# Graph network, two edge passes: three buffers for rows fetched by hand, in bodies of 16 groups, with byte offsets

## Chip, cores and metric

One core of one Trainium2 chip. The metric is the device time of one execution in microseconds (us), median of three runs. TensorE, VectorE, ScalarE, GpSimd and SyncE are PE, DVE, ACT, POOL and SP in the profile.

## What is computed

A graph of 12500 nodes with 128 features and 400000 edges, sorted by their target node. A relational layer and a message layer follow each other, each with a residual and a normalisation:

```python
hr = jnp.einsum('ni,rio->rno', feature, weight)          # 3 relations
msg = hr[rel_type, src] * norm[:, None]
h = jax.nn.relu(segment_sum(msg, dst))
x = _layernorm(x + h)

msg_in = jnp.concatenate([x[src], x[dst], edge_features], axis=-1)
messages = silu(msg_in @ W1 + b1) @ W2 + b2
aggregated = segment_sum(messages, dst) / clip(count, 1)
gate = sigmoid([x, aggregated] @ Wg + bg);  transform = tanh([x, aggregated] @ Wt + bt)
x = _layernorm(x + layernorm(gate * x + (1 - gate) * transform) * gamma + beta)
```

All of it is float32.

## The kernel before

Five phases run one after the other. The table phase (L145 to L294) multiplies all nodes by the three weights and stores the table `hr` in DRAM, 3 rows for each node. The relational phase is pass one over the edges. The node phase normalises and stores the table `hs`. The message phase is pass two over the edges. The update phase does gates and the last normalisations.

**Tiles and groups.** A tile is 128 edges, a group 8 tiles. There are 391 groups, in a hardware loop of 48 bodies of 8 groups (`STEPS`), and 7 groups behind it (`in_bodies`, L62). Both passes have to fetch one table row of 512 bytes for each edge. POOL does it with one indirect DMA per tile (L355 in pass one, L782 in pass two), into a ring of four group buffers `G`.

**Pass one.** For each group VectorE builds a one-hot matrix of targets (L426), TensorE multiplies it with the fetched rows into one block of 128 nodes (L501), and VectorE adds the block to `HU` (L435). A group whose edges lie in two blocks repeats this for the second (`S_x`, L441). VectorE counts its finished steps in `step_done`; POOL may gather group g once group g-3's step is done, and that step includes the sum of group g-4.

**Pass two.** TensorE multiplies the edge data (L992) and the targets' features (L998), VectorE adds the gathered rows (L964), ScalarE applies SiLU (L845), TensorE aggregates (L1004). SP loads the edge data and the targets of group g once group g-4 has been added (L815 to L818).

**Rows by hand.** The last two tiles of group 7 of each body are not gathered by POOL. The queues of SP and ACT fetch them row by row (`by_row`, L97): one register load brings 16 to 28 row numbers from SBUF (L100), then one DMA per row of 512 bytes goes out (L104). The rows land in a buffer `GH` of two tiles, one of each queue, which is free again (`hand_free`) once VectorE has added the group's sum. In pass one SP takes 128 rows per body in loads of 16, and ACT 64 rows in each half of a body, behind its fetch of the edges' numbers for the next half, which waits for VectorE's step (L388, L389). In pass two SP takes 128 rows in five of its eight steps (`SP_SHARES`), behind the loads of edge data; ACT takes 64 in six steps (`ACT_SHARES`), behind SiLU; POOL gathers the other 64 of that tile with an indirect DMA of half height (L789). At the start of pass one VectorE turns all source and type numbers of these rows into row numbers of `hr`, in one operation on one partition (L456).

Of the kernel before, what the change touches and what calls it, by code (L numbers as in the profile page):

```python
# [22 lines left out]
I32 = mybir.dt.int32  # L23
BF16 = mybir.dt.bfloat16
# [24 lines left out]
HALVES = -(-GROUPS // HALF)  # L49
EPAD = GROUPS * GE  # L50
# [4 lines left out]
UW = D + 1  # L55
BANK = 512
# [3 lines left out]
def ds(i, n=1):  # L60
    return bass.ds(i, n)
# [16 lines left out]
def by_hand(i, s):  # L78

    return s == STEPS - 1 and i is not BODIES  # L80


def tiles_of(i, s, by_hand_too=0):

    if by_hand(i, s):
        return GROUP - BY_HAND + by_hand_too
    return LAST_TILES if is_last(i, s) else GROUP


def landed(i, s, by_hand_too=0):  # L90


    per_body = STEPS // RING * GROUP - (BY_HAND - by_hand_too if s % RING == RING - 1 else 0)
    return 16 * (per_body * i + GROUP * (s // RING) + tiles_of(i, s, by_hand_too))


def by_row(nc, eng, engine, table, idx, rows, to, done):  # L97
# [16 lines left out]
class Build:  # L114


    def __init__(self, nc, stack):
        self.nc, self.stack = nc, stack
# [4 lines left out]
    def sem(self, name):  # L123
        return self.stack.enter_context(self.nc.semaphore(name))
# [12 lines left out]
def phase_tables(nc, keep, xT, w0, dst_tiles, hr):  # L137
# [4 lines left out]
    with ExitStack() as stack:  # L142
# [4 lines left out]
        dst_i = b.sb("dst_i", [P, TILES], I32)  # L147
        ext = b.sb("ext", [P, 2, GROUPS])
# [11 lines left out]
        dst_loaded = b.sem("dst_loaded")  # L160
        xT_loaded = [b.sem(f"xT_loaded{i}") for i in range(2)]
# [76 lines left out]
        def _(dve):  # L238
# [8 lines left out]

            def ranges():
# [34 lines left out]
            with dve.Fori(0, CHUNKS // 2) as i:  # L283
# [7 lines left out]
                with dve.If(i == 1):  # L291
                    extremes()
                with dve.If(i == CHUNKS // 4):
                    ranges()  # L294


def phase_relational(nc, keep, meta, wts, hand, hr, update_weights):
# [5 lines left out]
    with ExitStack() as stack:  # L303
# [47 lines left out]
        def _(pool):  # L351
            def gather(s, tiles):
                for u in range(tiles):
# [3 lines left out]
                        in_offset=bass.IndirectOffsetOnAxis(ap=idx[s // HALF][:, col:col + 1], axis=0),  # L357
                    ).then_inc(gathered[s % RING], 16)

            def step(i, s, g):  # L360
                if s % HALF == 0:
                    pool.wait_ge(idx_ready, 2 * i + s // HALF + 1)

                wait_apart(pool, step_done, g + 3, passed)
                gather(s, tiles_of(i, s))
# [4 lines left out]
        def _(sp):  # L370
            sp.dma_start(hand_src[:, :], hand[0:1, 0:BY_HAND * BODIES * P]).then_inc(hand_loaded, 16)
            sp.dma_start(hand_typ[:, :], hand[1:2, 0:BY_HAND * BODIES * P]).then_inc(hand_loaded, 16)
# [5 lines left out]
            sp.wait_ge(hand_ready, 1)  # L378
            with sp.Fori(0, BODIES) as i:
                wait_apart(sp, hand_free, i + 1, passed)  # L380
                for r in range(0, P, 16):
                    by_row(nc, sp, mybir.EngineType.SP, hr, hand_idx[0:1, ds(2 * i * P + r, 16)], range(r, r + 16),
                           GH[:, 0:P], hand_sp)

        @block.scalar
        def _(act):
# [5 lines left out]
            act.wait_ge(hand_ready, 1)  # L392
            act.wait_ge(folded, 2)
            nc.scalar.activation(keep["w2b"][:, :], fold_ps[:, 0:2 * D], ACT.Copy)
            nc.scalar.activation(whole[:, 0, :], fold_ps[0:1, 2 * D:4 * D], ACT.Copy).then_inc(b2b_ready, 1)
            def step(i, s, g):
                m = s // HALF
                if s % HALF == 0 and not (i is BODIES and m == 1):
                    act.wait_ge(step_done, RING + 1 + g + 1)
                    load(2 * i + m + 1, 1 - m)  # L400
                if s % HALF == 0 and i is not BODIES:
                    if m == 0:
                        wait_apart(act, hand_free, i + 1, passed)
                    for r in range(m * P // 2, (m + 1) * P // 2, 16):
                        by_row(nc, act, mybir.EngineType.Activation, hr, hand_idx[0:1, ds((2 * i + 1) * P + r, 16)],
                               range(r, r + 16), GH[:, P:2 * P], hand_act)

            in_bodies(act, step)

# [1029 lines left out]
```

## Time and profile before

| | us |
|---|---|
| median of three runs | 8119.03 (8116.29 to 8122.98) |
| the profiled execution: device time | 8122.93 |
| its span, first to last instruction | 8121.1 |
| POOL busy | 5939.2 (73%) |
| TensorE busy (matmuls) | 4790.3 (59%) |
| VectorE busy | 3718.8 (46%) |
| ScalarE busy | 666.1 (8%) |
| granted TensorE clock, mean | 0.761 of full speed |

Busy times don't contain the work of sequencers: issuing a DMA, loading registers, waiting. So the rows by hand show up in no engine's busy time; they are in the timelines of the queues, as SPq and ACTq. An indirect DMA of POOL does count as busy while it writes its descriptors. The rows below read "what was written <- what was read", `x` with a number is a count, and the brackets or the column behind the bar tell what the engine waited for. "issue" is waiting that no recorded event ends.

### The profile page before, as it was taken

Reading aid. Unit: us, or ns where it says so; the run is one execution under the profiler, and the core shown is the slowest. Engines: PE = TensorE matmul, PEld = TensorE weight load, DVE = VectorE, ACT = ScalarE, POOL = GpSimd, SP = SyncE. Lnnn points to the kernel's source line nnn. Section 1 sums busy time; section 2 is a strip of 40 time slices with the busy share of each in tenths; the row PEclk is TensorE's granted clock in tenths of the full one; section 3 lists DMA queues with packets and bytes.
Section 4 is the critical chain, followed back from the end, with each engine's and each line's share of the span. In section 5 each row is a group of like instructions: output and inputs, shape, how many; then the busy total and the mean of one; then the engine's idle time right before and its main releaser. Section 6 shows DMA issues by size and latency. Waiting matters only on the chain. (4 is left out here: it accounts for less than half of the span.)

```text
span 8121.1 us, 169772 instructions
## 1 busy us (share of the span) xinstructions
PE 4790.3 (59%) x27831; PEld 4375.5 (54%) x27832; DVE 3718.8 (46%) x8514; ACT 666.1 (8%) x776; POOL 5939.2 (73%) x6202
## 2 busy tenths in 40 slices
PE   5334444444444444444566777777777777777777
PEld 3333333334444444444566666666666676777764
DVE  4333333434444444444544444444444455555557
ACT  1000000000000000000111111111111111111115
POOL 4777777777777777777277777777777777777776
PEclk7566556666666666666788888888888898989988
DMA  4222222222222222222544444444444444444442
GB/s 164 57 57 57 57 57 57 57 57 57 57 57 57 57 57 57 57 58 56 158 131 139 131 140 132 135 141 129 141 129 141 138 132 140 131 137 129 141 128 82
DMA packets 446938, 811.13 MB, mean 100 GB/s; under 512 B 176709, under 2 KB 237222, under 8 KB 443974
## 3 DMA queue, kind: packets, MB, share of 16 engines
q0 software_dynamic: 195392, 398.98, 19.1%
q1 hardware_dynamic: 157942, 342.43, 12.5%
q10 hardware_dynamic: 92562, 61.01, 2.5%
q14 instruction: 1022, 8.37, 0.3%
q8 instruction: 20, 0.33, 0.0%
HBM read 756.89 MB, written 44.98 MB: 99 GB/s over the span
## 5 line engine op out<-in xcount | busy, mean ns | idle before, releaser
L355 POOL DMA_INDIRECT G<-hr,idx x3029 | 2871.9, 948 | 979.3 <-issue 955.3
L782 POOL DMA_INDIRECT mG<-hs,mmeta_sb x3029 | 2858.9, 944 | 951.6 <-issue 915.8
L501 PE MATMUL ps<-G,S 128*128 128x128 f32 x6064 | 1267.8, 394 | 1776.5 <-DMA G<-hr,idx 1374.2
L501 PEld LDWEIGHTS ps<-G,S 128*128 128x128 f32 x6064 | 1191.5, 301 | 1844.4 <-issue 1096.6
L998 PE MATMUL ps<-Hd,ST 128*128 x6256 | 1021.9, 330 | 961.1 <-DVE ST L881 955.7
L998 PEld LDWEIGHTS ps<-Hd,ST 128*128 128x128 f32 x6256 | 936.5, 237 | 1118.0 <-issue 1118.0
L426 DVE TENSOR_SCALAR S<-ps,rel,w_sb 128x128 f32<-128x128 f32 x3128 | 1033.3, 407 | 14.3
L964 DVE TENSOR_TENSOR pre<-ps,mG 128x1024 f32<-128x1024 f32 (+1 forms) x391 | 465.6, 1191 | 1194.7 <-DMA mG<-hs,mmeta_sb 987.8
L1004 PE MATMUL ps<-A,mS 128*128 128x129 f32 x6256 | 819.7, 287 | 0.2 <-ACT A L845 0.2
L1004 PEld LDWEIGHTS ps<-A,mS 128*128 128x128 f32 x6256 | 795.8, 205 | 0.4 <-ACT A L845 0.4
L992 PE MATMUL ps<-w1e_sb,ea 128*128 128x256 f32 x3128 | 755.2, 385 | 53.6 <-DMA ea<-in_edges 51.0
L435 DVE TENSOR_TENSOR HU<-HU,ps 128x128 f32 x391 | 113.1, 289 | 1302.5 <-PE ps L501 1164.4
L845 ACT ACTIVATE A<-pre 128x1024 f32<-128x1024 f32 x391 | 413.6, 1058 | 3370.3 <-DVE pre L964 3330.3
L881 DVE TENSOR_TENSOR ST<-dst_all,ps 128x1024 f32<-128x1024 int32 x391 | 476.4, 1218 | 356.3 <-issue 287.6
L992 PEld LDWEIGHTS ps<-w1e_sb,ea 128*128 128x128 f32 x3128 | 571.0, 193 | 123.1 <-issue 39.8
L501 PE MATMUL ps<-G,S_x 128*128 128x128 f32 x1492 | 348.2, 426 | 369.3 <-DVE S_x L426 354.5
L501 PEld LDWEIGHTS ps<-G,S_x 128*128 128x128 f32 x1492 | 321.2, 327 | 395.9 <-DVE S_x L426 379.9
L877 DVE TENSOR_TENSOR mS<-ps,mrel 128x1024 f32<-128x1024 f32 x391 | 478.9, 1225 | 13.4
L687 ACT ACT_TABLE_LOAD x7 | 9.0, 1283 | 3798.3 <-PEq L303 3793.0
L422 DVE TENSOR_SCALAR rel<-dstf,neg_kb 128x8 f32<-128x8 f32 x391 | 103.7, 265 | 470.8 <-issue 470.8
L426 DVE TENSOR_SCALAR S_x<-ps,rel_x,w_sb 128x128 f32<-128x128 f32 x776 | 256.3, 407 | 3.6
L998 PE MATMUL ps<-Hd,ST_x 128*128 x1552 | 212.2, 296 | 0.0
(130 smaller groups left out, 2676.1 us busy)
## 6 DMA issues: line engine op xcount, KB each, us to landing
dst_all<-in_dst_row SPq DMA_DIRECT2D x391, 512.0 KB
ea<-in_edges SPq DMA_DIRECT2D x391, 256.0 KB
GH<-hr SPq DMA_DIRECT2D x6144, 0.5 KB
GH<-hr ACTq DMA_DIRECT2D x6144, 0.5 KB
mGH<-hs SPq DMA_DIRECT2D x6144, 0.5 KB
mGH<-hs ACTq DMA_DIRECT2D x3072, 0.5 KB
G<-hr,idx POOLq DMA_INDIRECT x3029
mG<-hs,mmeta_sb POOLq DMA_INDIRECT x3029
```

What stands on the lines that cost most here:

```text
L355: nc.gpsimd.indirect_dma_start(out=G[s % RING][:, u * P:(u + 1) * P], out_offset=None, in_=hr, in_offset=bass.IndirectOffsetOnAxis(ap=idx[ ...
L426: last = nc.vector.tensor_scalar(out[:, u * P:(u + 1) * P], iota_ps, rel_t[:, u:u + 1], w_sb[m][:, c0 + u:c0 + u + 1], ALU.is_equal, ALU.mult)
L435: nc.vector.tensor_tensor(HU[:, ds(lo * UW, D)], HU[:, ds(lo * UW, D)], acc, ALU.add).then_inc(acc_free, 1)
L501: last = nc.tensor.matmul(out, onehot[:, u * P:(u + 1) * P], rows, start=(u == 0), stop=(u == GROUP - 1))
L782: nc.gpsimd.indirect_dma_start(out=G[s % RING][:, u * P:(u + 1) * P], out_offset=None, in_=hs, in_offset=bass.IndirectOffsetOnAxis(ap=meta ...
L845: nc.scalar.activation(A[s % 2][:, :, 0:D], pre[s % 2][:, :].rearrange("p (u f) -> p u f", u=GROUP), ACT.Silu).then_inc(silu_done, 1)
L877: return nc.vector.tensor_tensor(out[:, :].rearrange("p (u n) -> p u n", u=GROUP), nodes, dsts, ALU.is_equal)
L881: return nc.vector.tensor_tensor(out[:, :], dst_all[s % RING][:, :], node_ps[:, ds(k)].to_broadcast([P, GE]), ALU.is_equal)
L964: nc.vector.tensor_tensor(pre[s % 2][:, 0:n], h_ps[s % 2][:, 0:n], G[s % RING][:, 0:n], ALU.add).then_inc(h_added, 1)
L992: last = nc.tensor.matmul(h_ps[s % 2][:, 2 * v * P:2 * (v + 1) * P], ea[s % RING][:, v * P:(v + 1) * P], w1e_sb[:, :], start=(2 * v * P % ...
L998: last = nc.tensor.matmul(h_ps[s % 2][:, u * P:(u + 1) * P], onehot_T[:, u * P:(u + 1) * P], Hd[:, ds(k * D, D)], start=False, stop=True, ...
L1004: last = nc.tensor.matmul(out, onehot[:, u * P:(u + 1) * P], A[s % 2][:, u, :], start=(u == 0), stop=(u == GROUP - 1))
```

## The change

- The loop has 24 bodies of 16 groups; 7 groups stay behind it.
- There are three buffers `GH`, for groups 6, 10 and 15 of a body, each with semaphores and offset buffers of its own for either queue. SP and ACT fill them one after the other.
- Pass one: two tiles each for groups 6, 10 and 15, so 6 tiles of 128 rows per 16 groups, 384 rows for each queue. It was 4 tiles and 256 rows for each queue.
- Pass two: two, one and two tiles, so 5 per 16 groups and 320 rows for each queue; the single tile of group 10 is split by halves. It was 3 tiles and, on POOL, a half gather in each of two bodies: 256 rows on SP and 128 on ACT. The half gather is gone.
- Row numbers become byte offsets. The table phase computes them on 128 partitions into a DRAM tensor `hand_at`; each pass fetches 128 or 64 of them at a time. The DMA of a row sees table and destination as bytes, so that the offset in the register is used as it is.
- Register loads hold up to 28 numbers (`MOST_ROWS`) in pass one too.
- Semaphores of the first two phases are cleared by SP at the end of the node phase.

```diff
+HAND_AT = (6, 10, 15)
+HAND_TILES = ((2, 2, 2), (2, 1, 2))
+SP_STEPS = ((0, 24), (0, 24), (0, 20), (0, 20), (0, 20), (0, 20), (1, 24), (1, 20), (1, 20),
+            (2, 24), (2, 24), (2, 20), (2, 20), (2, 20), (2, 20), (None, 0))
+ACT_STEPS = ((0, 24), (0, 24), (0, 24), (0, 20), (0, 20), (0, 16), (1, 24), (1, 24), (1, 16),
+             (2, 24), (2, 24), (2, 24), (2, 20), (2, 20), (2, 16), (None, 0))
+ACT_HALVES = (((0, 0, 104),), ((0, 104, 128), (1, 0, 80)), ((1, 80, 128), (2, 0, 56)), ((2, 56, 128),))
...
 def by_row(...):
-        idx, engines=[engine], min_val=0, max_val=table.shape[0] - 1,
+        offsets, engines=[engine], min_val=0, max_val=(table.shape[0] - 1) * ROW_BYTES,
...
-    for r, row in zip(rows, picked):
-        eng.dma_start(to[r:r + 1, :], table[ds(row), :]).then_inc(done[r % len(done)], 16)
+    flat = table.rearrange("n f -> (n f)").bitcast(U8).rearrange("(o b) -> o b", o=1)
+    for r, at in zip(rows, picked):
+        eng.dma_start(to[r:r + 1, :].bitcast(U8), flat[:, ds(at, ROW_BYTES)]).then_inc(done[r % len(done)], 16)
...
 # pass one, SP
+                for j in range(len(HAND_AT)):
+                    wait_apart(sp, hand_free, len(HAND_AT) * i + j + 1, passed)
+                    wait_apart(sp, hand_loaded[0][j], 16 * (i + 1), passed)
+                    for r in range(0, P, MOST_ROWS):
+                        end = min(r + MOST_ROWS, P)
+                        by_row(nc, sp, mybir.EngineType.SP, hr, hand_rows[0][j][0:1, r:end], range(r, end), GH[j][:, 0:P], hand_sp[j])
+                    sp.dma_start(hand_rows[0][j][:, :], hand_source(hand_at, i + 1, 0, j, 0)).then_inc(hand_loaded[0][j], 16)
...
 # pass one, ACT
+                    if not (i is BODIES and s // HALF == (REST - 1) // HALF):
+                        act.wait_ge(step_done, RING + 1 + g + 1)
+                        load(h + 1, 1 - m)
+                    if i is not BODIES:
+                        for j, first, end in ACT_HALVES[s // HALF]:
+                            take(i, j, first, end)
...
 # pass one, VectorE, at its start
-            nc.vector.scalar_tensor_tensor(out=hand_idx[:, :], in0=hand_src[:, :], scalar=float(NREL), in1=hand_typ[:, :],
-                                           op0=ALU.mult, op1=ALU.add).then_inc(hand_ready, 1)
...
 # pass two, POOL
-                gather(s, tiles_of(i, s))
-                if by_hand(i, s):
-                    wait_apart(pool, hand_free, i + 1, passed)
-                    gather_half(s)
+                gather(s, tiles_of(i, s, 1))
...
 # pass two, SP behind its loads of edge data, ACT behind SiLU
+                if i is not BODIES and SP_STEPS[s][1]:
+                    take(sp, mybir.EngineType.SP, 0, SP_STEPS, i, s, hand_sp)
...
 # node phase, SP
+            for sem in keep["spent"]:
+                sp.sem_clear(sem)
```

How the instructions stand on SP in pass one, at the start of a body, before. `hand_src` holds the row numbers, `GH` is the buffer, and an ISA row is a register operation:

```order
L379 ISA
L100 ISA
L100 TENSOR_LOAD hand_src
L104 ISA
L104 DMA GH<-hr 1x128
L104 ISA
L104 DMA GH<-hr 1x128
```

and so on, eight times 16 rows. The same place in the changed program, with `hand_rows` for the offsets; the last transfer fetches the offsets of the next body:

```order
L144 ISA
L133 TENSOR_LOAD hand_rows
L138 DMA GH<-hr 1x512 x28
L133 TENSOR_LOAD hand_rows
L138 DMA GH<-hr 1x512 x28
L133 TENSOR_LOAD hand_rows
L138 DMA GH<-hr 1x512 x28
L133 TENSOR_LOAD hand_rows
L138 DMA GH<-hr 1x512 x28
L133 TENSOR_LOAD hand_rows
L138 DMA GH<-hr 1x512 x16
L441 ISA
```

Between two rows stands no register operation any more, and there are 5 register loads for 128 rows in place of 8. This piece comes three times in a body of 16 groups.

ACT in pass one, changed program, at the second of the four stretches of a body: the rest of the first buffer, which group 6 waits for, and the start of the second stand behind the fetch of edge numbers.

```order
L448 ISA
L448 DMA meta_sb<-in_meta 128x96
L449 ISA
L449 DMA w_sb<-in_wts 128x32
L133 TENSOR_LOAD hand_rows
L138 DMA GH<-hr 1x512 x24
L468 ISA
L468 DMA hand_rows<-hand_at 1x128
L144 REGISTER_ALU
L133 TENSOR_LOAD hand_rows
L138 DMA GH<-hr 1x512 x28
```

So ACT has four such fetches and 15 register loads per 16 groups, where it had four fetches and 16 loads for 256 rows.

## Rows read from the trace of the kernel before

**Rows 1.** Groups of instructions by form: busy us, mean ns | idle us, releasers
```profile
L355 POOL DMA_INDIRECT G<-hr,idx x3029 | 2871.9, 948 | 979.3 <-issue 955.3 <-DVEq L483 17.6 <-DVE idx L415 6.4
...
L789 POOL DMA_INDIRECT mGH<-hs,mmeta_sb x48 | 43.3, 903 | 14.6 <-issue 14.6
...
L441 DVE TENSOR_TENSOR HU<-HU,ps 128x128 f32 x97 | 28.0, 289 | 380.5 <-PE ps L501 348.7 <-issue 31.8
```

**Rows 2.** Busy us (instructions) of PE, PEld, DVE, ACT, POOL in two stretches
```profile
2000.00:2774.00 774.00, 350.53 (x1664) 331.06 (x1664) 334.47 (x1079) 0.00 (x0) 584.99 (x620) 0.64 0.23 57
5000.00:5787.00 787.00, 565.49 (x3648) 519.20 (x3648) 363.33 (x486) 96.86 (x90) 594.74 (x631) 0.88 0.45 137
```

**Rows 3.** Who waited for whom: total us, times, longest us
```profile
PE ps L501 <- DMA GH<-hr: 353.9, 47, 15.2
...
POOL G L355 <- DVEq L483: 17.6, 52, 2.0
```

**Rows 4.** The same of SP's queue
```profile
SPq L111 <- DVEq L477: 515.7, 47, 25.9
...
SPq L816 <- DVE pre L964: 144.3, 45, 8.7
```

**Rows 5.** Timeline of ACT's queue, pass one: start us, duration us, what
```profile
2020.10 0.36 ACTq L388 DMA_DIRECT2D meta_sb<-in_meta  x1
...
2022.46 30.43 ACTq L104 DMA_DIRECT2D GH<-hr  x64
2058.78 0.36 ACTq L388 DMA_DIRECT2D meta_sb<-in_meta  x1
```

**Rows 6.** Timelines of 2 us on SP, 4 us on ACT
```profile
2000.07 1.86 SPq L104 DMA_DIRECT2D GH<-hr  x5
...
2023.90 4.14 ACTq L104 DMA_DIRECT2D GH<-hr  x11
```

**Rows 7.** Line 104, the rows: duration ns, least, median and most
```profile
L104 SPq FUSED_REGOPS  x12288: 37/37/43, 124.5 to 7820.7; - x199
...
L104 SPq MOVE GH<-hr x6144: 29/29/42, 124.5 to 3837.5; - x199
L104 SPq DMA_DIRECT2D GH<-hr x6144: 224/225/312, 124.6 to 3837.6; - x199
...
L104 ACTq DMA_DIRECT2D GH<-hr x6144: 234/235/574, 127.3 to 3843.7; - x199
```

**Rows 8.** Line 100, the register loads: the same columns
```profile
L100 SPq TENSOR_LOAD <-hand_src x384: 1137/1142/1385, 123.2 to 3830.1; - x192
...
L100 ACTq TENSOR_LOAD <-hand_src x384: 1196/1219/1393, 125.9 to 3836.0; - x192
L100 ACTq TENSOR_LOAD <-mhand_rows x288: 718/958/1052, 4064.6 to 7808.0; - x144
L100 SPq TENSOR_LOAD <-mhand_rows x240: 1602/1630/1923, 4054.2 to 7809.6; - x120
```

**Rows 9.** Timeline of all engines about groups 6 and 7 of a body
```profile
2039.05 0.29 DVE L435 TENSOR_TENSOR HU<-HU,ps 128x128 f32 x1 [5.68 <-PE ps L501]
...
2046.48 0.29 DVE L441 TENSOR_TENSOR HU<-HU,ps 128x128 f32 x1 [4.00 <-PE ps L501]
...
2054.12 2.90 PE L501 MATMUL ps<-G,S 128*128 128x128 f32 x12 [5.80 <-DMA GH<-hr]
```

**Rows 10.** Start of pass one on POOL and on VectorE
```profile
103.06 13.16 POOL L355 DMA_INDIRECT G<-hr,idx  x1 [53.47 <-issue]
...
101.98 12.94 DVE L456 SCALAR_TENSOR_TENSOR hand_src<-hand_src,hand_typ 1x12288 int32<-1x12288 int32 x1
```

**Rows 11.** Timeline of SP's queue in pass two
```profile
5040.92 0.36 SPq L817 DMA_DIRECT2D ea<-in_edges  x1
...
5043.65 9.78 SPq L104 DMA_DIRECT2D mGH<-hs  x24
5053.78 0.36 SPq L817 DMA_DIRECT2D ea<-in_edges  x1
```

More of the change, by code:

```diff
@@ L391, in _ @@
             load(0, 0)
-            act.wait_ge(hand_ready, 1)
+            for j in range(len(HAND_AT)):
+                act.dma_start(hand_rows[1][j][:, :], hand_source(hand_at, 0, 1, j, 0)).then_inc(hand_loaded[1][j], 16)
             act.wait_ge(folded, 2)
@@ L395, in _, with take @@
             nc.scalar.activation(whole[:, 0, :], fold_ps[0:1, 2 * D:4 * D], ACT.Copy).then_inc(b2b_ready, 1)
-            def step(i, s, g):
[L397 to L406, printed above, removed]
+            def take(i, j, first, end):
+                if first == 0:
+                    wait_apart(act, hand_free, len(HAND_AT) * i + j + 1, passed)
+                    wait_apart(act, hand_loaded[1][j], 16 * (i + 1), passed)
+                for r in range(first, end, MOST_ROWS):
+                    upto = min(r + MOST_ROWS, end)
+                    by_row(nc, act, mybir.EngineType.Activation, hr, hand_rows[1][j][0:1, r:upto], range(r, upto), GH[j][:, P:2 * P],
+                           hand_act[j])
+                if end == P:
+                    act.dma_start(hand_rows[1][j][:, :], hand_source(hand_at, i + 1, 1, j, 0)).then_inc(hand_loaded[1][j], 16)
+            def step(i, s, g):
+                if s % HALF == 0:
+                    h, m = half_of(i, s)
+                    if not (i is BODIES and s // HALF == (REST - 1) // HALF):
[4 more added lines that the diff above has]
+                            take(i, j, first, end)
             in_bodies(act, step)
+            for j in range(len(HAND_AT)):
+                act.wait_ge(hand_loaded[1][j], 16 * (BODIES + 1))
         @block.vector
@@ L498, in aggregate @@
                 for u in range(GROUP):
-                    h = u - GROUP + BY_HAND
-                    rows = GH[:, h * P:(h + 1) * P] if by_hand(i, s) and h >= 0 else G[s % RING][:, u * P:(u + 1) * P]
+                    h = u - GROUP + 2
+                    if u >= GROUP - by_hand(i, s, 0):
+                        rows = GH[HAND_AT.index(s)][:, h * P:(h + 1) * P]
+                    else:
+                        rows = G[s % RING][:, u * P:(u + 1) * P]
                     last = nc.tensor.matmul(out, onehot[:, u * P:(u + 1) * P], rows, start=(u == 0), stop=(u == GROUP - 1))
@@ L775, in phase_messages, with hand_load, take @@
         block = stack.enter_context(nc.Block())
+        def hand_load(eng, e, j, i):
+            rows = hand_part(e, j, 1)[2]
+            eng.dma_start(hand_rows[e][j][:, 0:rows], hand_source(hand_at, i, e, j, 1)).then_inc(hand_loaded[e][j], 16)
+        def take(eng, engine, e, steps, i, s, done):
+            j, n = steps[s]
+            before = sum(m for z, m in steps[:s] if z == j)
+            _, first, rows = hand_part(e, j, 1)
+            at = 1 if HAND_TILES[1][j] == 1 else e
+            if before == 0:
+                wait_apart(eng, hand_free, len(HAND_AT) * i + j + 1, passed)
+                wait_apart(eng, hand_loaded[e][j], 16 * (i + 1), passed)
+            by_row(nc, eng, engine, hs, hand_rows[e][j][0:1, before:before + n], range(first + before, first + before + n),
+                   GH[j][:, at * P:(at + 1) * P], done[j])
+            if before + n == rows:
+                hand_load(eng, e, j, i + 1)
         @block.gpsimd
@@ L847, in step @@
                 m = s // HALF
[L848 to L858 removed]
+                if s % HALF == 1 and not (i is BODIES and m == (REST - 1) // HALF):
+                    load(half_of(i, s)[0] + 1, 1 - m % 2)
+                if i is not BODIES and ACT_STEPS[s][1]:
+                    take(act, mybir.EngineType.Activation, 1, ACT_STEPS, i, s, hand_act)
             in_bodies(act, step)
[L861 removed]
+            for j in range(len(HAND_AT)):
+                act.wait_ge(hand_loaded[1][j], 16 * (BODIES + 1))
         @block.vector
```

210 lines of the change are left out of this document (111 added, 99 removed).

## Prediction

> **What bounds the kernel now.** I read the costliest groups first, then the busy time in two equal stretches, then who waited for whom, and last the timelines of the two queues that carry the rows.
>
> In both edge passes POOL's gathers set the pace. Pass one has 3029 of them on L355 [rows 1], one per tile of 128 edges, and nearly all of the idle time before them is "issue", the fixed gap of 0.3 us between two gathers. A stretch of 774 us in pass one holds 620 gathers, one per 1.248 us; in pass two 787 us hold 631, one per 1.247 us [rows 2]. POOL waits for VectorE's step count for only 17.6 us in the whole pass [rows 3]. So a body of 8 groups with 62 gathers lasts 62 x 1.248 = 77.4 us and 16 groups last 154.8 us. TensorE waited 353.9 us for rows by hand [rows 3], but gathers run three groups ahead, so POOL does not feel it.
>
> The next question is how much room the two hand queues have, since the change gives them more rows.
> - SP waits 515.7 us for its buffer in pass one, 11.0 us in each of 47 bodies [rows 4]. It works 77.4 - 11.0 = 66.4 us per 8 groups for 128 rows.
> - ACT begins a half of 64 rows at 2020.10, issues its last row at 2022.46 + 30.43 = 2052.89 and begins the next half at 2058.78 [rows 5]: 32.8 us of work in 38.7 us.
> - In pass two SP waits 144.3 us for VectorE's sums [rows 4], 3.0 us in each of 48 bodies: 75.6 us of work in 78.6.
>
> Both queues are filled to about 85% in pass one, and SP to 96% in pass two.
>
> **What one row costs, before and after.** On SP five transfers take 1.86 us, so the distance is (1.86 - 0.225)/4 = 0.409 us; on ACT eleven take 4.14 us, (4.14 - 0.235)/10 = 0.390 us [rows 6]. Each consists of a register operation of 37 ns, a move of 29 ns and the transfer of 225 ns (235 on ACT) [rows 7]; the other 118 ns on SP (89 on ACT) are three gaps of 39 (30) ns. The order of the changed program shows the register operation gone. The offset comes ready in bytes, and the transfer still moves one row of 512 bytes. The unknown is what this saves. Lower bound: nothing, if the queue accepts no transfer sooner. Upper bound: the operation, its gap and part of the transfer, should that get shorter with bytes as its type. I take the operation and one gap, 37 + 39 = 76 ns on SP and 37 + 30 = 67 ns on ACT, because the transfer itself took its usual 225 ns in all but a few of 6144 cases [rows 7], so it looks like a cost of its own. A row then costs 0.333 us on SP and 0.323 us on ACT.
>
> Loading the offsets into registers stays. Sixteen take 1.142 us on SP and 1.219 us on ACT, eight took 0.718 us on ACT [rows 8]; on ACT a load is thus 0.22 us plus 63 ns for each register. Around each load ACT loses another 0.56 us: 64 rows in 30.43 us [rows 5] less 63 x 0.390, a last transfer of 0.235, three loads of 1.22, and 0.27 of the slow first transfer leave 1.7 us for three loads.
>
> **Pass one, ACT.** The new body of 16 groups carries 384 rows on ACT, as six of the old halves do: 6 x 32.8 = 197 us. Against these six:
> - rows: 384 x 0.067 = -25.7;
> - loads: 24 of 16 registers, 24 x (1.22 + 0.56) = 42.7, become 15 of up to 28: 15 x 0.22 + 384 x 0.063 + 15 x 0.48 = 34.7; -8.0;
> - edge data are fetched 4 times, not 6, at 1.15 us: -2.3;
> - three fetches of offsets and their waits: +1.5.
>
> That is 162.5 us of work for 122 gathers, which take 122 x 1.248 = 152.3 us. In addition ACT waits at the start of each body for VectorE's step, which needs group 15's matmuls, which need ACT's last rows. The same chain is visible now: last row at 2052.89, matmuls at 2054.12, next start at 2058.78, 5.9 us [rows 5, 9]. A group whose edges span two blocks adds 2039.05 to 2046.48, 7.4 us, in 97 of 391 groups [rows 1, 9]: +1.8. A body becomes 162.5 + 7.7 = 170.2 us. POOL can be only three groups ahead, so it stops and runs at ACT's pace.
>
> **Pass one, SP.** Three old bodies, 3 x 66.4 = 199.2 us, carry 384 rows. Less 384 x 0.076 = 29.2, less about 4 for nine fewer loads, less 5 for two fewer loop ends, plus 1.5 for fetches and waits: 162.5 us. That too is above 152.3 but below 170.2, and hidden behind ACT.
>
> Sum of pass one: 24 x (170.2 - 154.8) = +370. At its end the seven groups without rows by hand find three already gathered: -3 x 8 x 1.248 = -30. So +340 us.
>
> **Start of pass one.** VectorE's operation on 12288 indices lasts 12.94 us and POOL's first gather beside it 13.16 us [rows 10], against a mean of 0.948 [rows 1]. The change does this arithmetic in the table phase, on 150 columns of 128 partitions, under other work. -12 us. Clearing some 40 semaphores on SP at the end of the node phase counts nothing: SP has issued its last load there, and the other engines still work on it. Uncovered it would be 40 times a move and a gap [rows 7], 3 us.
>
> **Pass two.** POOL: five tiles by hand in place of two tiles and a half gather per 8 groups: 24 gathers of 1.248 and 48 of 0.903 + 0.30 fewer [rows 1, 2], -30 - 58 = -88 us, if POOL stays the bound: 153.5 us per body in place of 157.2. But SP now carries 320 rows beside the edge data of 16 groups. A step with 24 rows lasts 12.86 us (5040.92 to 5053.78) [rows 11]; less 23 x 0.409 + 0.225 and less 1.62 of register load [rows 8], 1.6 us remain for the edge data and everything else. Sixteen steps of 1.6 us are 25.6; 320 rows at 0.333 are 106.6; five loads of 24 registers at 1.62 and ten of 20 at 1.4 are 22.1; three fetches of offsets, their waits and one loop end 4.4: 158.7 us. SP takes POOL's place as the bound, the gain of 88 us is lost, and 24 x (158.7 - 157.2) = +36 us come on top (bounds: -88 once SP needs under 153.5, +100 if it needs 161.4).
>
> **Sum.** 340 - 12 + 36 = +364 us on the profiled execution's 8122.9, 8487; that execution lies 3.9 us above the median of the runs. Forecast: **8483 us**. Its own range is 8330 to 8630: 10 ns per row are 92 us in pass one, and pass two has 60 us to either side.
>
> **A rule weighed.** The rows say 71 to 76 ns per register at 16 registers [rows 8]. The Trainium skill, "Runtime: NRT & Kernel Launch", section "Instruction fetch mechanics", puts a TENSOR_LOAD at about 200 ns per register even in bulk. By that rule, as an estimate, the 384 registers of a body in pass one cost 77 us on a queue, not 28, and pass one alone grows by another 1200 us. It speaks against the change even more than my sum does, but the trace doesn't bear it out.
>
> **Rivals.**
> 1. Faster: the transfer itself shrinks as well. Point of decision: ACT must save (170.2 - 152.3)/384 = 47 ns more per row, so a row at 0.276 us or less, with SP under 0.306. Then POOL stays the bound in both passes: 48 gathers fewer (-60), -88, -12, so 7959. For it: ACT's transfers range from 234 to 574 ns [rows 7], so more than the instruction enters their time. Against it: nothing in the trace shortens one below 224 ns. Chance 0.22.
> 2. Between: a row at about 0.300 on ACT and 0.310 on SP. ACT's body is then 161.4 us and SP's in pass two 151.4: pass one 24 x 6.6 - 30 = +128, pass two -88, start -12: 8147, in a range of 8080 to 8250. Chance 0.09.
> 3. The distance doesn't shrink because the queue paces it, so the bytes do nothing. ACT 162.5 + 25.7 + 7.7 = 195.9 us per body, +24 x 41.1 - 30 = +956; SP in pass two 158.7 + 24.3 = 183.0, +24 x 25.8 = +619; less 12: 9682. Against it: the transfer's duration doesn't vary, as it would with a full queue. Chance 0.04.
> 4. Long register loads are dearer than the line through 8 and 16 registers says. If each register beyond 16 costs three times the 63 ns, ACT's twelve loads of 24 to 28 per body in pass one gain some 1.4 us each, +430 with the rest, and SP's fifteen in pass two 0.5 to 1.0 us each, +240: some 9150. Against it: among SP's loads of 24 and 28 registers the longest took 1.923 us [rows 8], 69 ns per register. Chance 0.01. The skill's rule above points this way.
>
> **How the numbers follow.** Forecast 0.64, rivals 0.22, 0.09, 0.04 and 0.01. Faster by over 0.2% (16 us, about what runs that spread over 7 us can tell): rival 1 and a fifth of rival 2, 0.24. Within 0.2%: 0.02. Slower: 0.74. The forecast's own range with rival 2 holds two thirds, so the range has to reach rival 1 at 7959; it ends with the forecast's own, and rivals 3 and 4 are left out: 7945 to 8630.
>
> **What the changed profile would show.** Right: 28 rows on a queue in 9.2 us (now 11.4); an idle time of some 400 us (24 x 17.9) before POOL's gathers in pass one, ended by VectorE's step; TensorE's wait for rows by hand several times the 353.9 us; a body of pass one at 170 us; ACT hardly waiting except at body starts; in pass two no waits on SP; a first gather of 1 us. Wrong: 28 rows in under 7.9 us, a POOL that never waits, and bodies of 152 and 153.5 us would mean rival 1; 28 rows in 11.4 us rival 3; a load of 28 registers of far over 2 us rival 4. The step on which everything hangs is the 67 ns per row.

## The result and the profile after

The changed kernel takes 8905.2 us, median of four runs (8903.1 to 8907.8); the kernel before took 8120.3 beside it. The ratio is 1.097, 95% interval 1.095 to 1.099: slower by 785 us. The forecast was slower by 364, in a range that ended at 8630. The direction and the first half of the mechanism held; the size did not.

Two groups of the page and the first and last start of the gathers in each pass (columns as in [rows 1]; the two later rows give least, median and most ns, then first and last start):

```profile
L410 POOL DMA_INDIRECT G<-hr,idx x2981 | 2813.6, 944 | 1576.5 <-issue 905.7
L882 POOL DMA_INDIRECT mG<-hs,mmeta_sb x3005 | 2835.3, 944 | 1272.9 <-issue 880.2
L577 PE MATMUL ps<-G,S 128*128 128x128 f32 x5968 | 1123.4, 365 | 2408.6 <-DMA GH<-hr 1773.7
```
```profile
L410 POOL DMA_INDIRECT G<-hr,idx x2981: 938/944/1295, 103.8 to 4442.3; - x199
L882 POOL DMA_INDIRECT mG<-hs,mmeta_sb x3005: 938/944/982, 4589.7 to 8669.2; - x188
```

Pass one went from 3796.7 us (103.1 to 3899.8) to 4338.5, +542; pass two from 3839.6 (4048.9 to 7888.5) to 4079.5, +240; that is all but 1 us of what the two profiled executions differ by (8121.1 and 8903.7 us). The forecast had +328 (its 340 less the 12 of the first gather) and +36. A single gather costs what it did, 944 ns, the first one 1.3 us instead of 13.16 [rows 10]. But POOL's idle time before its gathers, almost wholly "issue" in [rows 1], now has a large part that is not.

Who waited for whom (us in total, times, longest):

```profile
PE ps L577 <- DMA GH<-hr: 1773.7, 72, 37.3
...
DVE pre L1045 <- DMA mGH<-hs: 779.3, 72, 18.1
POOL G L410 <- DVEq L556: 670.5, 178, 14.4
...
DVE idx L489 <- DMA w_sb<-in_wts: 415.9, 53, 16.1
```

POOL's wait for VectorE's step was 17.6 us [rows 3] and is 670.5; TensorE's wait for rows by hand was 353.9 and is 1773.7. The third grew as well: in pass two VectorE waits at every one of the 72 groups with rows by hand, 10.8 us each. In the kernel before it waited at 46 of 48 such groups, 5.9 us each:

```profile
DVE pre L963 <- DMA mGH<-hs,mmeta_sb: 270.0, 46, 9.0
```

SP's queue still waits in pass two, which the forecast said it would not, and longer than the 144.3 us of before [rows 4]:

```profile
SPq L907 <- DVE pre L1047: 282.6, 80, 12.8
```

**The row's price** is as forecast. Transfers and register loads (least, median and most ns), then ten rows on SP and seventeen on ACT:

```profile
L138 SPq DMA_DIRECT2D GH<-hr x9216: 224/225/418, 118.2 to 4277.2; - x197
...
L138 ACTq DMA_DIRECT2D GH<-hr x9216: 234/235/559, 121.4 to 4387.2; - x197
```
```profile
L133 ACTq TENSOR_LOAD <-hand_rows x360: 1297/1903/2188, 119.0 to 4380.7; - x180
```
```profile
2022.94 3.09 SPq L138 DMA_DIRECT2D GH<-hr  x10
```
```profile
2084.09 5.43 ACTq L138 DMA_DIRECT2D GH<-hr  x17
```

(3.09 - 0.225)/9 = 0.318 us on SP (forecast 0.333) and (5.43 - 0.235)/16 = 0.325 on ACT (0.323). The transfer did not get shorter, the register operation is gone. A load of 28 registers has a median of 1.903 us, 68 ns per register; the line 0.22 + 28 x 0.063 gave 1.98. The Trainium skill's 200 ns per register ("Runtime: NRT & Kernel Launch", "Instruction fetch mechanics") would be 5.6 us, as an estimate; the page describes these loads as coming from HBM, while `hand_rows` lies in SBUF, and for that the measured 68 ns decide.

**Pass one.** ACT's queue over one body of 16 groups:

```profile
2066.85 0.23 ACTq L468 DMA_DIRECT2D hand_rows<-hand_at  x1
2076.64 0.36 ACTq L448 DMA_DIRECT2D meta_sb<-in_meta  x1
2077.16 0.35 ACTq L449 DMA_DIRECT2D w_sb<-in_wts  x1
2080.12 41.09 ACTq L138 DMA_DIRECT2D GH<-hr  x104
2121.46 0.36 ACTq L448 DMA_DIRECT2D meta_sb<-in_meta  x1
...
2124.14 8.33 ACTq L138 DMA_DIRECT2D GH<-hr  x24
2132.64 0.23 ACTq L468 DMA_DIRECT2D hand_rows<-hand_at  x1
2135.11 30.98 ACTq L138 DMA_DIRECT2D GH<-hr  x80
2166.34 0.36 ACTq L448 DMA_DIRECT2D meta_sb<-in_meta  x1
```
```profile
2214.17 28.00 ACTq L138 DMA_DIRECT2D GH<-hr  x72
2242.32 0.23 ACTq L468 DMA_DIRECT2D hand_rows<-hand_at  x1
2252.37 0.36 ACTq L448 DMA_DIRECT2D meta_sb<-in_meta  x1
```

The queue issues without a stop, from 2076.64 to 2242.55, 165.9 us, and stands still only at the body's start, 9.8 us here and 9.6 us at the start before. Over the 24 bodies the body is 178.4 us (the fetch of a body's last row list is issued at 4387.5 in the last body, its first at 173.7 in the first; (4387.5 - 173.7 - 109.7)/23, with 109.7 between the two in this body). The forecast was 170.2. SP's queue pauses between its pieces of 128 rows in the same stretch, here from 2127.80 to 2143.16, which includes a load of 1.9 us:

```profile
2078.42 48.97 SPq L138 DMA_DIRECT2D GH<-hr  x128
2127.57 0.23 SPq L441 DMA_DIRECT2D hand_rows<-hand_at  x1
2143.16 49.00 SPq L138 DMA_DIRECT2D GH<-hr  x128
```

**Pass two.** ACT up to a hand group (group 6 of a body):

```profile
5953.41 1.06 ACT L931 ACTIVATE A<-pre 128x1024 f32<-128x1024 f32 x1 [6.14 <-DVE pre L1047]
5955.50 8.10 ACTq L138 DMA_DIRECT2D mGH<-hs  x24
5963.72 1.06 ACT L931 ACTIVATE A<-pre 128x1024 f32<-128x1024 f32 x1 [9.24 <-issue]
...
6000.96 1.06 ACT L931 ACTIVATE A<-pre 128x1024 f32<-128x1024 f32 x1 [7.27 <-issue]
6001.11 0.36 ACTq L920 DMA_DIRECT2D mmeta_sb<-in_meta  x1
6002.82 5.70 ACTq L138 DMA_DIRECT2D mGH<-hs  x16
6008.68 0.23 ACTq L860 DMA_DIRECT2D mhand_rows<-hand_at  x1
6017.87 1.06 ACT L931 ACTIVATE A<-pre 128x1024 f32<-128x1024 f32 x1 [15.86 <-DVE pre L1047]
```
```profile
6016.55 0.42 DVE L1045 TENSOR_TENSOR pre<-ps,mGH 128x256 f32<-128x256 f32 x1 [16.23 <-DMA mGH<-hs]
```

From 5953.41 to 6008.52 ACT goes from SiLU to rows to SiLU with "issue" as the only idle time: it is the queue that sets the pace, not SP's. The last of the 128 rows is issued at 6008.52. VectorE adds that group 8.0 us later, and until then ACT has nothing to do, since its next SiLU needs this very sum. This happens three times per body.

### The profile page after: what moved, and what is told of

Its sections match the earlier page's. It is cut to its first block and busy times, and to the rows that moved or that the text cites. A ratio compares the mean times of both kernels' runs of the same rounds, so it can differ in the third digit from the quotient of the medians.

```text
span 8903.7 us, 172157 instructions
## 1 busy us (share of the span) xinstructions
PE 4700.0 (53%) x27831; PEld 4249.7 (48%) x27832; DVE 3712.7 (42%) x8540; ACT 635.4 (7%) x751; POOL 5814.1 (65%) x6082
## 5 line engine op out<-in xcount | busy, mean ns | idle before, releaser
L410 POOL DMA_INDIRECT G<-hr,idx x2981 | 2813.6, 944 | 1576.5 <-issue 905.7
L577 PE MATMUL ps<-G,S 128*128 128x128 f32 x5968 | 1123.4, 365 | 2408.6 <-DMA GH<-hr 1773.7
L577 PEld LDWEIGHTS ps<-G,S 128*128 128x128 f32 x5968 | 1049.9, 272 | 2476.3 <-issue 2153.0
L1081 PE MATMUL ps<-Hd,ST 128*128 x6256 | 938.1, 312 | 849.7 <-DVE ST L961 848.3
L1081 PEld LDWEIGHTS ps<-Hd,ST 128*128 128x128 f32 x6256 | 861.6, 220 | 1002.2 <-issue 1000.5
L1087 PE MATMUL ps<-A,mS 128*128 128x129 f32 x6256 | 870.6, 297 | 263.6 <-ACT A L931 263.1
L1075 PE MATMUL ps<-w1e_sb,ea 128*128 128x256 f32 x3128 | 798.3, 401 | 115.7 <-issue 58.6
L1047 DVE TENSOR_TENSOR pre<-ps,mG 128x1024 f32<-128x1024 f32 (+2 forms) x391 | 462.1, 1182 | 812.4 <-DMA mG<-hs,mmeta_sb 443.2
L1075 PEld LDWEIGHTS ps<-w1e_sb,ea 128*128 128x128 f32 x3128 | 602.1, 203 | 196.3 <-issue 119.0
L1045 DVE TENSOR_TENSOR pre<-ps,mGH 128x256 f32<-128x256 f32 (+1 forms) x72 | 27.4, 380 | 779.3 <-DMA mGH<-hs 779.3
```

The costliest lines, as they stand in the source:

```text
L410: nc.gpsimd.indirect_dma_start(out=G[s % RING][:, u * P:(u + 1) * P], out_offset=None, in_=hr, in_offset=bass.IndirectOffsetOnAxis(ap=idx[ ...
L577: last = nc.tensor.matmul(out, onehot[:, u * P:(u + 1) * P], rows, start=(u == 0), stop=(u == GROUP - 1))
L1047: nc.vector.tensor_tensor(pre[s % 2][:, 0:n], h_ps[s % 2][:, 0:n], G[s % RING][:, 0:n], ALU.add).then_inc(h_added, 1)
L1075: last = nc.tensor.matmul(h_ps[s % 2][:, 2 * v * P:2 * (v + 1) * P], ea[s % RING][:, v * P:(v + 1) * P], w1e_sb[:, :], start=(2 * v * P % ...
L1081: last = nc.tensor.matmul(h_ps[s % 2][:, u * P:(u + 1) * P], onehot_T[:, u * P:(u + 1) * P], Hd[:, ds(k * D, D)], start=False, stop=True, ...
L1087: last = nc.tensor.matmul(out, onehot[:, u * P:(u + 1) * P], A[s % 2][:, u, :], start=(u == 0), stop=(u == GROUP - 1))
```

## The experiments

In the tables and expectations a pass is the time from the first to the last start of its gathers, divided by 391/16 = 24.44 where it is given per body; full bodies are a little longer than that, since the last seven groups have no rows by hand (177.5 and 178.4 us in the changed kernel's pass one). A queue's idle time is the sum of all gaps over 1.5 us between two of its instructions, so it contains the loop branch (about 2.5 us on ACT; on SP 2.5 in pass one and 4 in pass two); its work is the rest. Measured per full body, from the last list fetch of the first body to that of the last, ACT's queue in pass one of the changed kernel has 165.8 us of work and 12.6 idle, 10.1 of them the wait at the body's start. SP's queue has 154.7 us of work; the rest is idle, 19.5 us over all bodies and 25.8 in the last six. The 160 us of SP's work in the expectation of e11 are too many: they count the time behind SP's last instruction of the pass as work.

| run | us | ratio to before, 95% | pass one | pass two |
|---|---|---|---|---|
| before | 8120 | | 3796.7 | 3839.6 |
| changed | 8905 | 1.097, 1.095 to 1.099 | 4338.5 | 4079.5 |
| e1, tiles 4 and 3 | 8079 | 0.995, 0.993 to 0.996 | 3786.9 | 3816.0 |
| e2, 28 rows first | 8748 | 1.077, 1.075 to 1.079 | 4188.6 | 4079.8 |
| e3, shares a group earlier | 8784 | 1.081, 1.079 to 1.083 | 4341.7 | 3966.1 |
| e4, no byte offsets | 9801 | 1.207, 1.205 to 1.209 | 4836.3 | 4477.4 |
| e5, tiles 5 and 4 | 8032 | 0.989, 0.988 to 0.991 | 3771.1 | 3781.3 |
| e6, e2 and e3 | 8634 | 1.063, 1.062 to 1.065 | 4188.6 | 3967.2 |
| e7, short last share | 8891 | 1.095, 1.093 to 1.097 | 4344.5 | 4073.6 |
| e8, e1 without byte offsets | 8074 | 0.994, 0.993 to 0.996 | 3782.3 | 3811.0 |
| e9, light edge data | 8710 | 1.073, 1.071 to 1.074 | 4339.0 | 3883.5 |
| e10, e9 and e3 | 8622 | 1.062, 1.060 to 1.063 | 4338.5 | 3794.2 |
| e11, e2 with 24 rows fewer | 8623 | 1.062, 1.060 to 1.063 | 4063.0 | 4080.6 |
| e12, e5 without byte offsets | 8359 | 1.029, 1.027 to 1.031 | 4117.3 | 3781.2 |

**e1: the structure at the old load.** A slot with one tile gives each queue 64 rows, as slot 1 of pass two already has.

```diff
-HAND_TILES = ((2, 2, 2), (2, 1, 2))
+HAND_TILES = ((1, 1, 2), (1, 1, 1))
```
(ACT_HALVES, SP_STEPS and ACT_STEPS shortened to match.)

> The changed kernel's structure (bodies of 16, three buffers, byte offsets, row lists fetched from memory) with the number of hand tiles of before: four per 16 groups in pass one, three in pass two. Theory A (the structure is free, only the number of rows makes it slow): GpSimd's gathers bound both passes again, 124 x 1.248 = 154.8 us per body of 16 in pass one and 125 x 1.248 = 156.0 us in pass two, 8070 to 8110 us in all, a little under the kernel before. Rival B (the structure itself costs: one wait at a body start with the fetch of edge numbers behind it, three buffers freed late): at least 3 to 8 us more per body, 8180 us or more.

8079 us, theory A. Against the kernel before, pass two has 48 half gathers fewer and 24 whole ones more, 48 x 1.20 - 24 x 1.248 = 28 us, and the first gather gives 12: 40 us, and 42 were measured. Bodies of 16, three buffers and fetched row lists cost nothing by themselves.

**e2: pass one, rows ahead of the wait.**

```diff
 if s % HALF == 0:
     h, m = half_of(i, s)
+    parts = list(ACT_HALVES[s // HALF]) if i is not BODIES else []
+    if s == 0 and parts:
+        take(i, 0, 0, MOST_ROWS)
+        parts[0] = (0, MOST_ROWS, parts[0][2])
     if not (i is BODIES and s // HALF == (REST - 1) // HALF):
         act.wait_ge(step_done, RING + 1 + g + 1)
         load(h + 1, 1 - m)
```

> Changed kernel; in pass one ScalarE issues the first 28 rows of a body before it waits for VectorE's first group and fetches the edge numbers. Theory A (ScalarE's queue sets pass one, 165.5 us of work and 10.1 us of wait at the body start plus 2.5 us of loop branch): 28 rows of 0.325 us and their load are 11 us and fill the wait, a body goes from 178.6 us to 168 to 171, the whole from 8905 to 8670 to 8720 us. Rival B (SyncE and ScalarE hold each other through the shared hand groups, or the later fetch makes VectorE's preparing late by as much): less than 3 us per body, 8830 us or more.

8748: 6.1 us per body, more than rival B allows and 1.5 to 4.5 less than A expected. ACT idles 5.4 us of a body now, 2.5 of them its branch. The wait at the body's start was real and could be filled. VectorE's wait for edge numbers, 415.9 us in the changed kernel, fell although the fetch of half 0 now stands behind 28 rows, and so did the others:

```profile
PE ps L580 <- DMA GH<-hr: 1269.6, 63, 32.0
...
POOL G L410 <- DVEq L559: 514.5, 158, 15.2
...
DVE idx L492 <- DMA w_sb<-in_wts: 133.3, 34, 7.4
```

So the late fetch is a consequence of a queue that is behind, not a cause of its own.

**e11: pass one, less on ACT alone.**

```diff
-ACT_HALVES = (((0, 0, 104),), ((0, 104, 128), (1, 0, 80)), ((1, 80, 128), (2, 0, 56)), ((2, 56, 128),))
+ACT_HALVES = (((0, 0, 104),), ((0, 104, 128), (1, 0, 80)), ((1, 80, 128), (2, 0, 56)), ((2, 56, 104),))
```

> The kernel with 28 rows ahead of the wait (8748 us), and in pass one ScalarE issues 104 rows of slot 2 instead of 128, in one load less (24 rows of every body keep old contents, so the output isn't the reference's); SyncE's queue is as it was. Theory A (ScalarE's queue alone sets pass one: 166.6 us of work and 5.1 us idle of 171.7): about 10 us less work, the body falls to where SyncE's 160 us and its loop branch stand, 163 to 166 us, the whole at 8530 to 8610 us. Rival B (the two queues hold each other through the hand groups): less than 3 us per body, 8680 us or more.

This run leaves out 24 rows of each body; their place in `GH` keeps what it held. The body of pass one falls from 171.4 to 166.2 us, about half of the 9.4 us that left ACT's queue. The total, 8623, is 13 us over theory A's range. ACT has 157.5 us of work per body now and idles 9.7, 3.2 of them its branch. SP has not become the limit, as theory A wanted: its work is 156.4 us, and it still waits for its buffers, 4.5 us per body on average and 9.8 in the last six:

```profile
SPq L145 <- DVEq L556: 99.4, 17, 14.1
```

So here neither queue is full, and what holds the body 6 us above either queue's work and branch was not settled; that the two hold each other through the hand groups, rival B's mechanism, may be a part of it.

**e4, e8, e12: the byte offsets by themselves.** The lists hold row numbers and the transfer is addressed by row:

```diff
-    for r, at in zip(rows, picked):
-        eng.dma_start(to[r:r + 1, :].bitcast(U8), flat[:, ds(at, ROW_BYTES)]).then_inc(done[r % len(done)], 16)
+    for r, row in zip(rows, picked):
+        eng.dma_start(to[r:r + 1, :], table[ds(row), :]).then_inc(done[r % len(done)], 16)
```

> Changed kernel without the byte offsets: row numbers in the lists again, so the register operation before each row comes back (row 0.393 us on ScalarE, 0.409 us on SyncE in the kernel before, against 0.325 and 0.318 us). Theory A (both passes are set by the queues): pass one gains 384 x 0.067 = 26 us per body on ScalarE and 384 x 0.09 = 35 us on SyncE, pass two 320 x 0.09 = 29 us on SyncE less the 9.4 us that it waits now: 26 to 35 us and 15 to 29 us per body of 24.4, the whole at 9900 to 10450 us. Rival B (waits and buffers set it, not the rows): under 9300 us.

> Four hand tiles in pass one and three in pass two as in the first run, and without the byte offsets. Theory A (byte offsets save queue time only, and the queues idle 39 to 46 us of a body there): 256 x 0.09 = 23 us of SyncE's idle time are used up, and the time stays at 8079 us, within 15. Rival B (a row's issue time reaches the end even below full queues): 8150 us or more.

> The run with five and four tiles (8032 us) without the byte offsets. Theory A (byte offsets are worth only what pushes a queue over GpSimd's pace): SyncE idles 20.9 us and ScalarE 14.2 us of a body of pass one there; the register operations put 320 x 0.09 = 29 us and 320 x 0.067 = 21 us more on them, so 7 to 11 us per body come through, 170 to 270 us; in pass two 256 x 0.09 = 23 us stand against 26.4 us of idle, 0 to 60 us. The whole at 8200 to 8350 us. Rival B (as with four and three tiles, nothing comes through): under 8070 us.

At four and three tiles they are worth nothing (8074 for 8079). At five and four they are worth 327 us, all in pass one, 14.2 us per body (expected 7 to 11, and the total ended 9 us above the range: ACT's work grows by the 21 us, but its wait at the body's start, 12.5 us in e5, falls only to 5.6); at six and five 896 us, 20.4 and 16.3 us per body. The same instruction saved is worth nothing, then a part, then most of its time, as the queue passes POOL's pace. e4 came out 99 us under its range, and the miss lies in pass one, at 20.4 us for 26 to 35: ACT's work grows by 25.4 us there (165.8 to 191.2), and its wait at the body's start falls from 10.1 to 5.2. In pass two, within its range, SP's work grows by 26.6 us to 180.2, and its 9.2 us of waits are gone: there SP is the limit.

**e3: pass two, every share of ACT one group earlier.**

```diff
-ACT_STEPS = ((0, 24), (0, 24), (0, 24), (0, 20), (0, 20), (0, 16), (1, 24), (1, 24), (1, 16),
-             (2, 24), (2, 24), (2, 24), (2, 20), (2, 20), (2, 16), (None, 0))
+ACT_STEPS = ((0, 24), (0, 24), (0, 20), (0, 20), (0, 16), (1, 24), (1, 24), (1, 16),
+             (2, 24), (2, 24), (2, 24), (2, 20), (2, 20), (2, 16), (None, 0), (0, 24))
```
(The share of step 15 belongs to the next body; the first one is issued ahead of the loop.)

> Changed kernel; in pass two every share of rows of ScalarE is issued one group earlier (the first share of slot 0 at the end of the body before); same rows, same work. Theory A (the bubbles of pass two come from ScalarE's last share, which is issued only after the SiLU of the group right before the one that needs it, about 8 us of issue and 5 to 8 us until it has landed): the two long groups of 16.1 and 16.6 us fall to about 10, a body from 167.5 us to 156 to 161, SyncE's queue becomes the limit at about 158 to 161, the whole from 8905 to 8690 to 8760 us. Rival B (SyncE's queue or the landing of its rows sets pass two already, or the bubble only moves): less than 2 us per body, 8850 us or more.

8784, 4.6 us per body, 24 us over the range, but the wait for rows by hand is nearly gone. SP still idles 8.8 us per body, 4.1 of them its branch. What its waits hang on was not settled alone; with light edge data as well (e10) they are gone. VectorE's groups of that addition, in the changed kernel, in e3 and in e9 (busy us, mean ns, then idle before):

```profile
L1045 DVE TENSOR_TENSOR pre<-ps,mGH 128x256 f32<-128x256 f32 (+1 forms) x72 | 27.4, 380 | 779.3 <-DMA mGH<-hs 779.3
```
```profile
L1055 DVE TENSOR_TENSOR pre<-ps,mGH 128x256 f32<-128x256 f32 (+1 forms) x72 | 27.4, 380 | 248.8 <-DMA mG<-hs,mmeta_sb 132.7 <-DMA mGH<-hs 76.3 <-PE ps L1091 38.9
```
```profile
L1047 DVE TENSOR_TENSOR pre<-ps,mGH 128x256 f32<-128x256 f32 (+1 forms) x72 | 27.4, 381 | 557.2 <-DMA mGH<-hs 545.4 <-PE ps L1083 11.9
```

**e7: pass two, a shorter last share.**

```diff
-ACT_STEPS = ((0, 24), (0, 24), (0, 24), (0, 20), (0, 20), (0, 16), (1, 24), (1, 24), (1, 16),
-             (2, 24), (2, 24), (2, 24), (2, 20), (2, 20), (2, 16), (None, 0))
+ACT_STEPS = ((0, 28), (0, 28), (0, 24), (0, 24), (0, 20), (0, 4), (1, 24), (1, 24), (1, 16),
+             (2, 28), (2, 28), (2, 24), (2, 24), (2, 20), (2, 4), (None, 0))
```

> Changed kernel; in pass two ScalarE's shares are heavier at the front of a slot and the last share is 4 rows for 16 (28, 28, 24, 24, 20, 4). Theory A (the bubble is issue of the last share plus its landing): 12 rows x 0.325 = 3.9 us less at groups 6 and 15, the body from 167.5 to 159 to 162 us, the whole from 8905 to 8720 to 8790 us. Rival B (the landing, 5 to 8 us behind the other traffic of pass two, is all of it, or ScalarE is then late from the heavier shares): 8850 us or more.

8891, a gain of 15 us where A wanted 115 to 185: theory A falls as I had put it. The same stretch shows why.

```profile
5952.45 1.06 ACT L931 ACTIVATE A<-pre 128x1024 f32<-128x1024 f32 x1 [5.96 <-DVE pre L1047]
5954.77 9.39 ACTq L138 DMA_DIRECT2D mGH<-hs  x28
5964.28 1.06 ACT L931 ACTIVATE A<-pre 128x1024 f32<-128x1024 f32 x1 [10.78 <-issue]
...
6006.07 1.55 ACTq L138 DMA_DIRECT2D mGH<-hs  x4
6007.78 0.23 ACTq L860 DMA_DIRECT2D mhand_rows<-hand_at  x1
6016.55 1.06 ACT L931 ACTIVATE A<-pre 128x1024 f32<-128x1024 f32 x1 [10.56 <-DVE pre L1047]
```

From the body's first SiLU to the slot's last row it takes 6007.62 - 5952.45 = 55.2 us, and 55.1 before. A group with 28 rows lasts 11.8 us instead of 10.3, and what the last share saves the first ones have spent. ACT is late over the whole slot, so only the sum of its work counts, and behind it the landing. A full body of pass two in the changed kernel is ACT's own work, 141.2 us, plus the three landings, from the last row's issue to the addition, whose medians are 7.3, 7.1 and 8.9 us: 164.5 of 167.8 us.

**e9 and e10: why a landing takes 8 us.** The edge data are cut to an eighth, with the same instructions; the rest of both tiles is left at zero:

```diff
-sp.dma_start(ea[s % RING][:, :], edges[ds(g), :, :].rearrange("o p e -> (o p) e")).then_inc(ea_loaded[s % RING], 16)
-sp.dma_start(dst_all[s % RING][:, :], dst_row[ds(g), :].to_broadcast([P, GE])).then_inc(dst_loaded[s % RING], 16)
+sp.dma_start(ea[s % RING][:, 0:P // 2], edges[ds(g), :, 0:P // 2].rearrange("o p e -> (o p) e")).then_inc(ea_loaded[s % RING], 16)
+sp.dma_start(dst_all[s % RING][:, 0:P], dst_row[ds(g), 0:P].to_broadcast([P, P])).then_inc(dst_loaded[s % RING], 16)
```

> Changed kernel; in pass two each fetch of edge features brings 64 of 512 columns and each fetch of destination numbers 128 of 1024 (the rest is zero from one memset, so the output isn't the reference's); the same instructions are issued. Pass two moves 96 KB per group on SyncE's queue for 768. Theory A (ScalarE's three landings per body are slow, a median of 7.3, 7.1 and 8.9 us from the last row's issue to the add, because the rows stand behind the edge data): they fall to 2 to 4 us, the body of pass two from 167.5 us to 150 to 158, the whole from 8905 to 8600 to 8700 us. Rival B (a one-row transfer takes that long in pass two whatever else moves): 8860 us or more.

> The same lighter fetches on the kernel whose shares of pass two are a group earlier (8784 us). Theory A (there SyncE's queue, 154 us of work and 8.3 us of waits and loop branch per body, sets the 162.7 us, partly since its waits are for data that come late): between 154 and 160 us, the whole at 8580 to 8730 us. Theory C (SyncE's issuing alone sets it): 8750 to 8790 us, no change.

In e9 the time from the last row's issue to the addition falls from a median of 7.3, 7.1 and 8.9 us (slots 0, 1 and 2, all 24 bodies) to 3.7, 4.0 and 3.6, and the body from 166.9 to 158.9; the total is 10 us over the range. The body falls by less than the 12 us of the landings, since SP, with 153.4 us of work and 3 of branch, is nearly full then. That the amount of edge data lengthens the landing is shown. It fits what the Trainium skill says ("DMA: Bandwidth & Descriptors", "Queues, rings and completion order"): each DMA engine takes turns between the queues at the grain of whole packets. No run here shows the turns themselves, nor which resource the rows and the edge data share. Nor is the amount all of it. e4 has the full edge data, and in the body shown here its last row for group 6 is issued at 7003.37 (6996.76 + 6.61) and VectorE adds the group 1.75 us later. The third line is its wait for rows by hand in the whole pass, 779.3 us in the changed kernel:

```profile
6996.76 6.61 ACTq L137 DMA_DIRECT2D mGH<-hs  x16
7005.12 0.43 DVE L1044 TENSOR_TENSOR pre<-ps,mGH 128x256 f32<-128x256 f32 x1 [2.77 <-DMA mGH<-hs]
```
```profile
DVE pre L1044 <- DMA mGH<-hs: 120.5, 37, 8.3
```

Over its 24 bodies the landings of slots 0 and 2 have medians of 2.1 and 3.5 us there. A row follows the other at 0.39 us instead of 0.325, and SP paces the pass, so the edge data come at other moments; which of the two shortens the landing is open.

In e10 both cures meet: pass two is at 155.2 us per body, and SP idles only for its branch, 3.0 us. SP is the limit there, with 152.5 us of work beside light edge data, 2 us above POOL's own 153.4 us (3005 x 1.248 / 24.44).

**e6: both cures of ACT together.**

> Changed kernel with both rearrangements of ScalarE: 28 rows ahead of the wait at a body start in pass one, shares one group earlier in pass two. The passes are separate, so the gains of the two runs should add: 8905 - 158 - 121 = 8626 us, 8600 to 8650. It stays over the kernel before (8120), since ScalarE's 166 us of work per body and SyncE's 154 us with its waits remain. If part of either gain came from elsewhere: over 8660 us.

8634, the sum of the two gains within 8 us. The passes are independent.

**e5: five tiles in pass one, four in pass two.**

```diff
-HAND_TILES = ((2, 2, 2), (2, 1, 2))
+HAND_TILES = ((2, 1, 2), (1, 1, 2))
```

> The changed kernel's structure with five hand tiles per 16 groups in pass one and four in pass two. Theory A (the queues matter only where their rows take longer than GpSimd's gathers: a tile costs a queue some 26 us of a body, so five are about 140 us of work on ScalarE and SyncE in pass one, and four about 130 us on SyncE in pass two): GpSimd bounds both at 123 x 1.248 = 153.5 and 124 x 1.248 = 154.8 us, the whole at 8010 to 8050 us, 30 to 60 us under the run with four and three tiles. Rival B (the waits at body starts and before hand groups show as soon as the queues are three quarters full): 8150 us or more.

8032 us, ratio 0.989, 1.1% under the kernel before (interval 0.988 to 0.991), with the change's structure otherwise untouched (shares shortened to the tiles, as in e1). POOL is the bound in both passes again, and almost nothing but "issue" stands before its gathers:

```profile
L885 POOL DMA_INDIRECT mG<-hs,mmeta_sb x3029 | 2858.3, 944 | 951.8 <-issue 909.7 <-DMA mmeta_sb<-in_meta 32.7 <-DVE pre L1050 9.5
L409 POOL DMA_INDIRECT G<-hr,idx x3005 | 2836.5, 944 | 986.5 <-issue 946.1 <-DVEq L559 37.7 <-DVE idx L492 2.7
```

Against the kernel before, 24 whole gathers and 48 half ones fewer are 30 + 58 us; with the 12 of the first gather that gives 8022, and 10 us of it do not arrive.

## Why the prediction was wrong

Of the 421 us between the forecast of +364 and the result of +785, pass one holds 214 and pass two 204.

- **POOL bounds the kernel before**: right. e1 and e5 follow the count of gathers within 2 and 10 us.
- **The row's price**: right, 0.325 us for 0.323 on ACT, 0.318 for 0.333 on SP; the transfer stays at 225 and 235 ns. Rival 1 (a shorter transfer), rival 3 (no saving) and rival 4 (dear long loads) are ruled out by the same rows.
- **"A body becomes 162.5 + 7.7 = 170.2 us"** (pass one): the mechanism was right, ACT's queue with one wait per body and POOL stopped behind it, but both terms were mis-sized: 165.8 us of work for 162.5, and 12.6 idle for 7.7, 178.4 in all. The 7.7 lacked the loop branch of 2.5 us and were taken from one place in [rows 5, 9], where the chain is short; the wait itself is 10.1. Of the 3.3 us of work the rows account for 0.8. Another 1.7 lie in the sum itself: it takes 0.56 us off for each of the 24 old loads, but as it splits the 30.43 us of [rows 5], the first load of each of the six halves loses only 0.27. The rest was not traced. 24 x 8.2 = 197 us of the 214 that pass one is over its forecast.
- **"[SP] is above 152.3 but below 170.2, and hidden behind ACT"**: right, but its 162.5 us were too many: 154.7 us of work and 2.5 of branch, since a row is 15 ns cheaper on SP than forecast (384 x 0.015 = 5.8 us).
- **"SP takes POOL's place as the bound"** (pass two): this is the step whose mechanism failed. I priced POOL's and SP's bodies and never ACT's. SP's price was right, 153.6 us of work and 4.1 of branch for 158.7, but a full body lasts 167.8 us, and SP waits in it. ACT cannot run ahead as SP does, because its rows stand behind the SiLU of the group; with three hand groups per 16 its chain is 141 us of work and three landings, 23 us. In the kernel before it had 64 rows in 8 groups and a whole group between its last share and the addition; [rows 11], on which the step rests, show only SP. With VectorE waiting for that chain the pass ends 204 us over the +36. e3 and e9 took away either half of the chain, the timing and the landing, and gained 113 and 196 us.
- **Start of pass one, -12 us**: right, the first gather takes 1.3 us, and e1's sum closes with it.
- **What the profile would show**: 28 rows in 9.2 us came (9.39 in e7's rows); POOL's wait for VectorE's step is 670 us for some 400, in line with the longer body; "no waits on SP" in pass two did not come, and that alone would have told that SP is not the bound.
- **The range** ended with the forecast's own spread of the row's price. It had no rival in which a queue other than the two that were priced became the limit.

## What to carry to other kernels

Price every engine that takes part in a stage, in each stage, before naming the next bound; an engine whose extra work stands behind a result of the same step has no room, however idle it looks. Such work should be placed so that the last of it has a whole step, and its landing, to spare; making the last piece smaller does nothing when the whole row of pieces is late. Work taken off the bounding engine pays by its count (1.248 us per gather) until the engines that take it over reach the same pace: at five and four tiles the change gains 1.1%, at six and five it loses 9.7%.

## What the runs showed of the hardware

- A transfer of one row of 512 bytes takes its queue 225 ns on SP and 235 on ACT whether it is addressed by row or by byte; from row to row it is 0.318 and 0.325 us with one move, and the register operation adds the rest.
- In the changed kernel such a row takes 7 to 9 us from issue to use while 768 KB of other data per group move on the other queue, and 4 us or less with 96 KB (e9), although the row itself is 512 bytes. It is no fixed price of that traffic: with rows 0.39 us apart (e4) it was 2.1 and 3.5 us beside the same 768 KB.
- A load of 28 registers from SBUF takes 1.90 us, 68 ns per register.
- The end of a loop body leaves a queue still for 2.5 us on ACT and in pass one on SP, and for 4.1 us on SP in pass two of the changed kernel.
